# Expert results scattered into the output with accumulation, in place of a combine stage

**Profile.** How to read it: one execution, slowest core, us unless ns; L and a number is a source line. 1 busy time by engine, 2 the same in 40 slices (tenths; PEclk the granted TensorE clock), 3 DMA queues, 4 the chain that set the end, 5 groups by cost and what they waited for, 6 DMA issues and landing times. The chain is left out here.

```text
span 1508.6 us, 40179 instructions
## 1 busy us (share of the span) xinstructions
PE 1356.5 (90%) x9480; PEld 1164.3 (77%) x9481; DVE 1115.2 (74%) x4493; ACT 999.9 (66%) x2901; POOL 562.5 (37%) x872
## 2 busy tenths in 40 slices
PE   4999979999779999999999999969999999999950
PEld 2777769999748877777787878868888899999940
DVE  5999965666699998989898999867778544444426
ACT  3666646666479999999999999945455344444434
POOL 5777821112312111111111110017777655555530
PEclk9999989999989999999999999989999999999985
DMA  6333310000021111111111110043111332222227
GB/s 233 109 97 89 84 46 2 0 0 0 7 54 33 26 26 27 25 26 25 27 30 31 30 25 19 2 141 79 49 51 50 81 94 71 70 70 70 72 88 278
DMA packets 75952, 88.28 MB, mean 59 GB/s; under 512 B 10294, under 2 KB 56246, under 8 KB 75702
## 3 DMA queue, kind: packets, MB, share of 16 engines
q1 hardware_dynamic: 64870, 63.74, 15.3%
q0 software_dynamic: 8704, 17.91, 3.5%
q10 hardware_dynamic: 2256, 5.37, 1.0%
HBM read 56.50 MB, written 24.20 MB: 53 GB/s over the span
## 5 line engine op out<-in xcount | busy, mean ns | idle before, releaser
L1147 PE MATMUL c_po<-c_V,big 128*128 128x128 f32 x2048 | 275.4, 277 | 4.6 <-DVE c_z L944 2.1
L1049 ACT ACTIVATE big<-big,c_shift 128x256 f32<-128x256 f32 x512 | 259.3, 516 | 0.0
L1147 PEld LDWEIGHTS c_po<-c_V,big 128*128 128x128 f32 x2048 | 248.6, 192 | 13.1 <-DVE c_z L944 7.0
L913 DVE CUSTOM_DVE_ANT_0 big<-c_pk,c_mask 128x256 f32<-128x256 f32 x512 | 206.9, 416 | 5.7 <-PEq L485 5.2
L944 DVE SCALAR_TENSOR_TENSOR c_z<-c_po,c_inv,c_z 128x128 f32<-128x128 f32 x448 | 155.8, 348 | 46.2 <-ACT big L1049 17.9
L920 DVE SCALAR_TENSOR_TENSOR big<-big 128x512 f32<-128x512 f32 x256 | 171.3, 679 | 1.9 <-PE c_pk L1105 0.9
L1035 ACT COPY big<-c_pe 128x512 f32<-128x512 f32 x256 | 149.0, 582 | 33.7 <-PE c_pe L112 32.5
L1008 POOL TENSOR_TENSOR c_ve<-c_mv,lneps 128x2 f32<-128x2 f32 x32 | 15.9, 498 | 404.8 <-DVE c_mv L970 404.8
L1313 POOL DMA_INDIRECT rows_out<-e_y,e_to x144 | 140.0, 972 | 57.4 <-issue 57.4
L112 PE MATMUL c_pe<-ident,big 128*128 128x128 f32 x1024 | 153.6, 273 | 0.0
L1352 PE MATMUL d_py<-e_W,e_hT 128*128 x1152 | 140.6, 275 | 0.8 <-issue 0.8
(11 more groups left out here) (249 smaller groups left out, 3053.4 us busy)
## 6 DMA issues: line engine op xcount, KB each, us to landing
e_xg<-rows_in SPq DMA_DIRECT2D x72, 129.0 KB
a_AT<-in_adjT SPq DMA_DIRECT2D x32, 256.0 KB, 2.8
big<-in_WrT SPq DMA_DIRECT2D x32, 256.0 KB, 2.7
c_AN<-in_adj SPq DMA_DIRECT2D x32, 256.0 KB, 2.7
f_y<-rows_out SPq DMA_DIRECT2D x16, 512.0 KB, 5.0
X<-in_x SPq DMA_DIRECT2D x8, 512.0 KB, 4.2
out<-X ACTq DMA_DIRECT2D x8, 512.0 KB, 3.2
c_queriesT<-c_qkT SPq DMA_DIRECT2D x32, 96.0 KB
```

The lines of the kernel that those rows point to most:

```text
L913: dve.tensor_tensor_reduce(self.L[par(g)][:, t, h, :], self.p_k[h % 2][:, t * NODES:(t + 1) * NODES], self.mask[par(g)][:, t, :], 1.0, -3. ...
L1049: act.activation(self.E[par(g)][:, t, h, :], self.L[par(g)][:, t, h, :], ACT.Exp, bias=self.shift[par(g)][:, n:n + 1], accum_out=self.tota ...
L1147: mm = self.nc.tensor.matmul(self.p_o[i % 2][:, c:c + D], self.ET[w % 2][:, (2 * k + m) * P:(2 * k + m + 1) * P], self.V[par(g)][:, m, n % ...
```

**Old kernel.**

| what | value |
|---|---|
| median of the runs | 1508.77 us |
| the profiled execution | 1510.48 us |
| its span | 1508.6 us |
| stretch 1300 to 1350 us: TensorE, VectorE, GpSimd busy | 50.00, 21.96, 28.96 us |
| stretch 1450 to 1510 us: TensorE, VectorE, ScalarE busy | 2.54, 27.98, 19.70 us |
| GpSimd, issues of the expert scatters | 144, mean 972 ns |
| DMA share in stretches 1050 to 1200 us (routing) | 0.15, 0.16, 0.24 |
| DMA `f_y<-rows_out` in the combine: issue to landing | median 5.0 us |
| TensorE's last product begins, lasts | 1452.78, 0.28 us |

**Reference program.**

```python
def _L1_ffn_ref(x, Wr, W1s, b1s, W2s, b2s, W1p, b1p, W2p, b2p):
    B, S, D, F, E, K = (8, 1024, 128, 512, 8, 2)
    gelu = lambda t: jax.nn.gelu(t, approximate=False)
    shared = gelu(x @ W1s + b1s) @ W2s + b2s
    rw = jax.nn.softmax(x @ Wr, axis=-1)
    topw, topi = jax.lax.top_k(rw, K)
    topw = topw / jnp.sum(topw, axis=-1, keepdims=True)
    mask = jnp.sum(jax.nn.one_hot(topi, E, dtype=topw.dtype) * topw[..., None], axis=-2)
    h = gelu(jnp.einsum('bsd,edf->bsef', x, W1p) + b1p)
    priv = jnp.einsum('bsef,efd->bsed', h, W2p) + b2p
    routed = jnp.einsum('bsed,bse->bsd', priv, mask)
    return shared + routed
...
x = x + _L1_ffn_ref(_layernorm(x, axis=-1), L1_ffn_Wr, ...)
```

**Modification.** The output tensor gets 6144 spare rows behind the tokens. X is stored into it in five pieces as routing completes it, and zeros go into the spare rows. The payload of each routed row has a second extra column, the expert's weight. VectorE multiplies the result rows by it, and the indirect DMAs add the rows to the output in place of writing them to `rows_out`. Since two experts of one token add to the same row, GpSimd waits before a slot's scatters on the other buffer's semaphore, for a count from a table: at a change of expert for the scatter of the slot just before, otherwise for the one three slots back. The combine stage is gone.

```diff
-ROW = D + 1
+ROW = D + 2
+OUT_ROWS = TOKENS + PAD_TILES * P
+STORES = ((0, 8), (8, 16), (16, 24), (24, 28), (28, 32))
+SERIAL = 3
+ORDER_STEPS = 4
...
+                dve.wait_ge(self.weighed, count(s, TILES, back=2))
                 dve.wait_ge(self.product, count(s, 1))
-                dve.tensor_tensor(self.y[par(s)][:, :, :].rearrange("p t d -> p (t d)"), self.p_y[par(s)][:, 0:TILES * D], one(self.b2[:, bass.ds(e, 1), :]), ALU.add).then_inc(self.result, 1)
+                dve.tensor_tensor(self.plain[par(s)][:, :, :].rearrange("p t d -> p (t d)"), self.p_y[par(s)][:, 0:TILES * D], one(self.b2[:, bass.ds(e, 1), :]), ALU.add).then_inc(self.result, 1)
+                dve.wait_ge(self.aimed, count(s, 1))
+                dve.wait_ge(self.result, count(s, 1))
+                for t in range(TILES):
+                    dve.tensor_scalar(self.y[par(s)][:, t, :], self.plain[par(s)][:, t, :], self.to2[par(s)][:, t, 1:2].bitcast(F32), None, ALU.mult).then_inc(self.weighed, 1)
...
             if s := at(5):
+                other = self.scattered[1 - par(s)]
+                if isinstance(pair(s), int) and number(s) == 0:
+                    pool.wait_ge(self.based, 16 * (len(STORES) + 1))
+                if isinstance(pair(s), int) and number(s) == SERIAL - 1:
+                    pool.wait_ge(self.order, 2 * ORDER_STEPS)
+                if isinstance(pair(s), int) and number(s) < SERIAL:
+                    clear = 16 * TILES * (pair(s) + par(s))
+                else:
+                    clear = pool.value_load(one(self.slot_clear[0:1, bass.ds(pair(s), 1), par(s):par(s) + 1]), min_val=16 * TILES, max_val=8 * TILES * SLOTS)
                 pool.wait_ge(self.aimed, count(s, 1))
-                pool.wait_ge(self.result, count(s, 1))
-
+                pool.wait_ge(self.weighed, count(s, TILES))
                 pool.wait_ge(self.relay, count(s, 1, back=2))
+                if not isinstance(clear, int) or clear:
+                    pool.wait_ge(other, clear)
                 pool.tensor_tensor(self.waited[par(s)][:, :], self.ident[:, 0:1], self.ident[:, 0:1], ALU.mult).then_inc(self.relay, 1)
                 for t in range(TILES):
-                    pool.indirect_dma_start(out=self.rows_out, out_offset=bass.IndirectOffsetOnAxis(ap=self.to2[par(s)][:, t:t + 1], axis=0),
-                                                            in_=self.y[par(s)][:, t, :], in_offset=None).then_inc(self.scattered[par(s)], 16)
+                    pool.indirect_dma_start(out=self.out, out_offset=bass.IndirectOffsetOnAxis(ap=self.to2[par(s)][:, t, 0:1], axis=0),
+                                                            in_=self.y[par(s)][:, t, :], in_offset=None, compute_op=ALU.add).then_inc(self.scattered[par(s)], 16)
...
+                sp.dma_start(out[TOKENS:OUT_ROWS, :].rearrange("(n p) d -> p n d", p=P), padding[:, :, 0:D]).then_inc(after.based, 16)
                 sp.wait_ge(spare_rows, 16 * SPARE_TILES)
-
+                rows = out[0:TOKENS, :].rearrange("(p n) d -> p (n d)", p=P)
+
+                def store(i):
+                    first, end = STORES[i]
+                    sp.wait_ge(added, end)
+                    sp.dma_start(rows[:, first * NODES:end * NODES], X[:, first // 2:end // 2, :, :].rearrange("p j b d -> p (j b d)")).then_inc(after.based, 16)
+
+                for i in range(len(STORES) - 1):
+                    store(i)
...
                 for i in range(2 * EXPERTS):
                     gather(graph(i))
+                    if i == 1:
+                        store(len(STORES) - 1)
...
                         for k, sign in ((0, 0.5), (1, -0.5)):
-                            dve.tensor_scalar(one_of(weights, g, slice(k * TILES, k * TILES + TILES)), th[a][:, :], sign, 0.5, ALU.mult, ALU.add).then_inc(weighed, 1)
+                            dve.tensor_scalar(pay[k][phase(g)][:, :, D + 1], th[a][:, :], sign, 0.5, ALU.mult, ALU.add).then_inc(weighed, 1)
...
+                def clearance(first, slots):
+
+
+                    own = slice(first, first + slots)
+                    step(order, dve.memset(same[:, 0:1], 0.0))
+                    step(order, dve.tensor_tensor(same[:, 1:slots], slotf[:, 1:slots], slotf[:, 0:slots - 1], ALU.is_equal))
+                    step(order, dve.scalar_tensor_tensor(out=clearf[:, 0:slots], in0=same[:, 0:slots], scalar=-16.0 * TILES, in1=landed[:, :, :].rearrange("a j b -> a (j b)")[:, own],
+                                                         op0=ALU.mult, op1=ALU.add))
+                    step(order, dve.tensor_copy(slot_clear[:, :, :].rearrange("a j b -> a (j b)")[:, own], clearf[:, 0:slots]))
...
-        combine(nc, outer, X, weights, rows_out, out)
```

More of the change, by code:

```diff
@@ L1223, with __init__ @@
 class Experts:
-    def __init__(self, nc, outer, ctx, ident, slot_e, slot_row, rows_in, rows_out, expert_weights, weights_in, p_x, p_h, p_y):
-        self.nc, self.ident, self.slot_e, self.slot_row, self.rows_in, self.rows_out, self.weights_in = nc, ident, slot_e, slot_row, rows_in, rows_out, weights_in
+    def __init__(self, nc, outer, ctx, ident, slot_e, slot_row, slot_clear, rows_in, out, order, expert_weights, weights_in, p_x, p_h, p_y):
+        self.nc, self.ident, self.slot_e, self.slot_row, self.slot_clear, self.rows_in, self.out = nc, ident, slot_e, slot_row, slot_clear, rows_in, out
+        self.order, self.weights_in = order, weights_in
         self.p_x, self.p_h, self.p_y = p_x, p_h, p_y
@@ L1243, in __init__ @@
         self.hT = two("e_hT", [P, 4, NODES])
+        self.plain = two("e_plain", [P, TILES, D])
         self.y = two("e_y", [P, TILES, D])
-        self.to0 = two("e_to0", [P, TILES], I32)
-        self.to1 = two("e_to1", [P, TILES], I32)
-        self.to2 = two("e_to2", [P, TILES], I32)
+        self.to0 = two("e_to0", [P, TILES, 2], I32)
+        self.to1 = two("e_to1", [P, TILES, 2], I32)
+        self.to2 = two("e_to2", [P, TILES, 2], I32)
         self.waited = two("e_waited", [P, 1])
@@ L1262, in __init__ @@
         self.aimed = sem("e_aimed")
+        self.weighed = sem("e_weighed")
+        self.based = sem("e_based")
     def expert(self, eng, s):
@@ L1282, in body @@
                 dve.wait_ge(self.moved, count(s, 1))
-                dve.tensor_copy(self.to2[par(s)][:, :], self.to1[par(s)][:, :]).then_inc(self.aimed, 1)
+                dve.tensor_copy(self.to2[par(s)][:, :, :], self.to1[par(s)][:, :, :]).then_inc(self.aimed, 1)
                 e = self.expert(dve, s)
+                dve.wait_ge(self.weighed, count(s, TILES, back=2))
                 dve.wait_ge(self.product, count(s, 1))
-                dve.tensor_tensor(self.y[par(s)][:, :, :].rearrange("p t d -> p (t d)"), self.p_y[par(s)][:, 0:TILES * D], one(self.b2[:, bass.ds(e, 1), :]), ALU.add).then_inc(self.result, 1)
+                dve.tensor_tensor(self.plain[par(s)][:, :, :].rearrange("p t d -> p (t d)"), self.p_y[par(s)][:, 0:TILES * D], one(self.b2[:, bass.ds(e, 1), :]), ALU.add).then_inc(self.result, 1)
[3 more added lines that the diff above has]
+                    dve.tensor_scalar(self.y[par(s)][:, t, :], self.plain[par(s)][:, t, :], self.to2[par(s)][:, t, 1:2].bitcast(F32), None, ALU.mult).then_inc(self.weighed, 1)
             if s := at(1):
@@ L1295, in body @@
                 dve.wait_ge(self.kept, count(s, 1))
-                dve.tensor_copy(self.to1[par(s)][:, :], self.to0[par(s)][:, :]).then_inc(self.moved, 1)
+                dve.tensor_copy(self.to1[par(s)][:, :, :], self.to0[par(s)][:, :, :]).then_inc(self.moved, 1)
             if s := at(1):
@@ L1299, in body @@
                 dve.wait_ge(self.moved, count(s, 1, back=2))
-                dve.tensor_copy(self.to0[par(s)][:, :], self.xg[par(s)][:, :, D].bitcast(I32)).then_inc(self.kept, 1)
+                dve.tensor_copy(self.to0[par(s)][:, :, :], self.xg[par(s)][:, :, D:ROW].bitcast(I32)).then_inc(self.kept, 1)
         sweep(dve, 5, body, SLOTS, head=head)
@@ L1365, in tensor, with route @@
         sweep(pe, 4, body, SLOTS)
-def route(nc, outer, X, ident, mhalf, lneps, weights, slot_e, slot_row, rows_in, rows_out, route_weights, weights_in, expert_weights, expert_weights_in, d):
+def route(nc, outer, X, ident, slot_e, slot_row, slot_clear, rows_in, out, route_weights, weights_in, expert_weights, expert_weights_in, d):
     with ExitStack() as ctx:
@@ L1388, in route @@
         start8 = sb("d_start8", [P, TILES, EXPERTS])
-        target = sb("d_target", [P, GRAPHS // 2, 2, CHOICES * TILES], I32)
+        target = sb("d_target", [P, GRAPHS // 2, 2, TILES], I32)
         padding = sb("d_padding", [P, PAD_TILES, ROW])
@@ L1430, in route @@
         skip = sb("d_skip", [1, EXPERTS])
+        landed = sb("d_landed", [1, SLOTS // 2, 2])
+        same = sb("d_same", [1, SLOTS])
+        clearf = sb("d_clearf", [1, SLOTS])
         slot = sb("d_slot", [1, SLOTS])
@@ L1463, in route @@
         weighed = sem("d_weighed")
+        order = sem("d_order")
         def pad(eng, e):
@@ L1469, in pad @@
```

(50 more changed lines are left out.)

**Estimate beforehand.** TensorE was taken to bound the expert stage, and the last scatter to end the kernel: 1508.8 - 48 (combine) + 18 (changes of expert) + 3 (order tables, first serial slots) = 1482 us, range 1461 to 1518.

**After the run.** Change in run time: +0.58%.

The changed kernel takes 1517.4 us (median of four, 1515.85 to 1519.72) against 1507.9 us before: the ratio is 1.0058, with a 95% interval of 1.0046 to 1.0070. It is slower by half a per cent, though a whole stage of about 50 us is gone. The profiled execution's span went from 1508.6 to 1514.1 us.

What follows compares the result with a forecast made beforehand.

Steps and rivals of the forecast that it cites:

- The combine goes, and the last scatter ends the kernel, 48 us earlier: After the expert stage: without the combine, the last scatter ends the kernel at about 1460.5 us, 48 us earlier.
- Two issues with their gaps take about 2.9 us: Last scatter on GpSimd: its two issues with their gaps take about 2.9 us, after bias and weightings.
- The landing grows from 1.3 to 2.8 us behind the issue: End of a scatter: landing followed the issue by 1.3 us; reading its target too makes it 2.8 us.
- The loop is 4.15 us and the landing: Loop of the two buffers, expert stage: 4.15 us plus landing, so 6.95 of the 7.46 us of two slots.
- VectorE's waits of 0.70 and 1.08 us take up the weighting: VectorE in the expert stage: its existing waits of 0.70 and 1.08 us absorb the added weighting.
- Changes of expert give back 18 us: Expert stage: a scatter waits for the one before; up to 15 changes at 1.2 us each lose 18 us.
- The residual's stores under routing cost nothing: Routing: residual's stores and zeroed spare rows, 7.3 MB, move with DMA a quarter busy or less; counted as nothing.
- Slower only if the landing takes over 5 us: Expert stage: landing over 5 us makes the loop 9.2 us or more, ending about 1580 us; slower had chance 0.15.

**Why the prediction was wrong.**

The prediction was 1482 us with a range of 1461 to 1518 us, and "faster" with a chance of 0.80. The kernel takes 1517.4 us against 1507.9: the time is at the very edge of the range, and it moved the other way.

**The main cause is that an indirect DMA that accumulates costs GpSimd 1.56 us to issue, where a plain one costs 0.97 us.** In the changed kernel everything else kept, plain writes in place of the adding ones took 1471.3 us, 46 us less. The mean of the 144 issues is 972 ns before and 1565 ns after. With plain writes and small operations on GpSimd in place of the longer issue, the kernel took 1512.2 us and the expert stage (from the first to the last slot's scatter) 316.4 us, against 317.3 us in the changed kernel. These operations load GpSimd by some 0.2 to 0.3 us a slot more than the issue does, so they show the way in which the time is lost, not the exact share. Accumulation also brings the rows 0.4 us later behind the end of the issue, and what that costs alone was not measured.

**How 0.59 us an issue becomes 43 us in the stage.** TensorE needs 3.73 us a slot. GpSimd's work on a slot, from its opening operation to the end of the second issue, went from 2.9 to 4.07 us. Back to back, one slot's opening beside the last one's issue, its slots stand 3.8 to 3.9 us apart. The loop of each buffer is longer still (landing 1.82, copy of the targets 0.17, register load 0.86, bias 0.42, weighting and the hand-over to GpSimd 0.82, two issues with their gaps 4.07): 8.16 us for two slots, where TensorE takes 7.46. Of the 1.6 us that accumulation adds to this loop, 1.2 are the issues and 0.4 the landing (an estimate from the same rows with plain writes). So the loop set the pace of 4.1 us, with GpSimd's own round right behind it, and this is why moving the register load out of the loop gave only 8 us (1509.6 us).

**The parts add up, but the order's price depends on the issue.** Counted from the first slot's scatter to the last one's, the expert stage grew from 263.8 to 317.3 us. Of these 53.5 us, 10.7 are there with plain writes and no order at changes of expert (274.5 us), 21.8 come with accumulation alone (296.3 us), and 21.0 with the order on top (317.3 us). With plain writes the same order cost 0.2 us (274.7 against 274.5 us). With plain writes GpSimd stands idle 1.4 us before every second slot anyway, and at most changes of expert the landing it waits for comes within 0.1 us of that time (4.03 against 3.95 us from opening to opening). With accumulation the wait of 1.9 us has no idle time to fall into. So neither part can be priced without the other.

**The steps, one by one:**

- *The combine goes, and the last scatter ends the kernel, 48 us earlier.* Right, though its terms add up to 1459.7 us and not 1460.5: from the last slot's scatter to the end it went from 54.5 to 8.7 us, 45.8 us less.
- *Two issues with their gaps take about 2.9 us.* This step failed. The number was read from plain scatters and carried over to adding ones. Measured: 4.07 us.
- *The landing grows from 1.3 to 2.8 us behind the issue.* The extra cost of accumulation was put here, and too large. It took 3.3 us from the start of an issue to the landing at the median, 1.7 us behind the end of the issue. With this landing and plain issues the loop would be about 7.0 us by the rows (8.16 less 1.17), under the 7.46 us of TensorE; that is an estimate, no run had the one without the other.
- *The loop is 4.15 us and the landing.* It left out 0.86 us in which VectorE reads the expert number into a register. Before, that time was hidden in the wait for TensorE's product, and the row named TensorE as the releaser; it turned into path as soon as the loop was the limit.
- *VectorE's waits of 0.70 and 1.08 us take up the weighting.* Wrong. With plain writes the kernel took 1471.3 us with the weighting and 1461.3 without, the pace 3.86 against 3.73 us. Most of these waits was no free time: with plain writes and the weighting, when VectorE waited for no other engine, 0.86 and 0.5 to 0.6 us stood in the same two places as "issue", and the weighting with its gap takes 0.59 us. TensorE's row still read 49.99 of 50 us busy then, so a full row did not prove it the limit.
- *Changes of expert give back 18 us.* Nearly right in size, 21 us, from 14 changes; but it was argued for a GpSimd with slack, for which it is nothing.
- *The residual's stores under routing cost nothing.* Borne out: with plain writes and no weighting the stage has the length it had before, and the first slot's scatter came at 1188.7 us against 1190.3.
- *Slower only if the landing takes over 5 us.* The way to the other side was looked for in memory, and it lay in the engine that issues.

The changed kernel with plain writes and without its weighting, the order kept, shows what the missing combine was worth: 1461.3 us, 49 us less than before. Of it the weighting takes 10 and the accumulation with its order 46, and the sum is half a per cent slower. What stays open is why the accumulating issue takes longer. By the queue's totals each such scatter is 144 packets where a plain one is 32. The Trainium skill, in "DMA: Bandwidth & Descriptors" under "SWDGE vs HWDGE vs iDMA", says that for DMAs issued from GpSimd one of its cores computes the descriptors in software, and that accumulation is only to be had there. More entries to write would fit the 1.56 us, but no run here varied their number.

**What to carry to other kernels.**

Price an engine that only issues DMAs like any other: its round for one unit of work, and the loop of buffers that it closes, against the pace of the bottleneck, here 4.1 us a slot against 3.73. A gap that is put down to the bottleneck can hide work of the engine's own, as 0.86 us of register load did here. When an option is added to an instruction, the duration of the instruction without it is not evidence. The ordering wait here was free while the engines on its loop had slack (0.2 us) and cost 21 us once they had none, so take such a wait together with whatever else the change puts on that engine.

**What the runs showed of the hardware.**

- In the kernels before and after, an indirect DMA with addition took GpSimd 1.55 to 1.70 us to issue, one without 0.96 to 1.09 us, both for 128 rows of 512 bytes; landing took 3.3 us from the start of the issue, against 2.3 us for routing's plain scatters.
- Beside GpSimd memsets of 128x576 elements, VectorE's copies stretched from 0.43 to 0.68 and from 0.17 to 0.62 us; beside one-column multiplications, 0.77 us of them before each issue, the longer copy kept its 0.43 us.
- The DMA engines' share from 1300 to 1350 us nearly doubled with accumulation, from 0.23 with plain writes to 0.44, though fewer rows were moved in it.
- VectorE's read of a slot's expert number into a register took 0.86 us between two of its instructions, and the profile shows it as "issue" or as a wait for whatever ended last.
